# A vision tower on eight Trainium2 cores: spread weight loads, norm scaling moved behind the attention, other fillers

**Profile.** One profiled execution on the slowest core, in us unless ns is written; L12 is line 12 of the kernel. 1 busy time (PEld: TensorE's weight loads), 2 busy tenths in 40 slices (PEclk: granted clock), 3 DMA queues, 4 the chain that ended last, 5 costly groups with the idle time before them and its releaser, 6 DMA issues.

```text
span 239.3 us, 8738 instructions; the slowest of 8 cores (233.4 to 239.3 us)
## 1 busy us (share of the span) xinstructions
PE 217.7 (91%) x3878; PEld 141.7 (59%) x3878; DVE 157.2 (66%) x374; ACT 122.1 (51%) x243; POOL 106.0 (44%) x113
## 2 busy tenths in 40 slices
PE   8948999979987999998999999999996889999791
PEld 4638855546785565577855657875442564675361
DVE  7443748742575687638668763876975777876784
ACT  2342548742474787537668852856763503802130
POOL 8006183650088046404334650499998232632322
PEclk9995999985999999999999999999999988999997
DMA  3880008993046000000810000000000000000001
GB/s 66 267 228 28 3 0 240 255 344 146 3 134 266 3 3 3 4 3 3 290 65 3 1 5 3 4 3 3 3 3 0 0 3 0 0 4 0 0 3 22
DMA packets 3767, 14.42 MB, mean 60 GB/s; under 512 B 1012, under 2 KB 1457, under 8 KB 3602
## 3 DMA queue, kind: packets, MB, share of 16 engines
q1 hardware_dynamic: 3644, 13.77, 18.3%
q10 hardware_dynamic: 86, 0.09, 0.4%
HBM read 13.73 MB, written 0.13 MB: 58 GB/s over the span
## 4 chain that ended last, share of the span: by engine, by line
PE 68%; POOL 14%; DVE 9%; issue 5%; ACT 2%; DVEq 0%; POOLq 0%
PE banks_b L792 5%; PE banks_c L792 5%; PE banks_b L825 3%; PE banks_c L811 3%; PE banks_b L717 3%; PE banks_d L602 3%; PE banks_d L792 3%; PE banks_a L792 2%; PE banks_c L825 2%; PE banks_a L811 2%; PE banks_d L811 2%; PE banks_a L997 2%; PE banks_c L717 2%; POOL w_l L540 2%; PE banks_c L856 2%
## 5 line engine op out<-in xcount | busy, mean ns | idle before, releaser
L474 POOL CAST gs_h<-mode_products 128x384 f16<-128x384 f32 x18 | 9.0, 503 | 25.8 <-ACT mode_products L1088 25.8
L476 POOL TENSOR_TENSOR gs_l<-mode_products,gs_h 128x384 f16<-128x384 f32 x18 | 18.0, 998 | 1.4
L1053 ACT ACTIVATE s_block_diagonal<-s_spectrum 32x384 f32<-32x384 f32 x24 | 12.5, 523 | 9.1 <-DVE s_spectrum L1167 5.7
L602 PE MATMUL banks_b<-zeros 128*128 128x512 f16 x54 | 14.7, 402 | 0.0
L1105 ACT ACTIVATE s_block_diagonal<-banks_c 64x256 f16<-64x256 f32 x8 | 2.9, 376 | 22.6 <-PE banks_c L920 22.4
L1224 DVE SCALAR_TENSOR_TENSOR r_l<-banks_d,r_h 128x512 f16<-128x512 f32 x16 | 10.4, 686 | 5.3 <-ACT r_h L1078 5.2
L1224 DVE SCALAR_TENSOR_TENSOR r_l<-banks_b,r_h 128x512 f16<-128x512 f32 x16 | 10.3, 685 | 5.3 <-ACT r_h L1078 5.3
L454 POOL TENSOR_TENSOR q_full<-pack_rest,q_w_spread 128x1024 f32<-128x1024 f32 x3 | 5.8, 1928 | 17.1 <-PE banks_b L717 11.5
L1224 DVE SCALAR_TENSOR_TENSOR r_l<-banks_c,r_h 128x512 f16<-128x512 f32 x16 | 10.3, 685 | 4.4 <-ACT r_h L1078 4.4
L552 POOL TENSOR_TENSOR s_block_diagonal<-s_block_diagonal,minus_half 128x2 f32<-128x2 f32 x8 | 5.5, 694 | 16.7 <-DVE s_block_diagonal L1272 16.7
L1224 DVE SCALAR_TENSOR_TENSOR r_l<-banks_a,r_h 128x512 f16<-128x512 f32 x16 | 10.3, 685 | 4.0 <-ACT r_h L1078 4.0
(11 more groups left out here) (419 smaller groups left out, 751.7 us busy)
## 6 DMA issues: line engine op xcount, KB each, us to landing
mode_weights<-in_w_modes SPq DMA_DIRECT2D x12, 768.0 KB, 8.7
mode_weights<-in_split SPq DMA_DIRECT2D x1, 2024.0 KB, 7.8
head_acc<-in_x_head SPq DMA_DIRECT2D x8, 64.0 KB, 9.0
pack_half<-in_half SPq DMA_DIRECT2D x1, 312.0 KB, 10.9
pack_token<-in_token SPq DMA_DIRECT2D x1, 298.0 KB, 8.8
pack_last<-in_last SPq DMA_DIRECT2D x1, 256.0 KB, 8.2
pack_rest<-in_rest SPq DMA_DIRECT2D x1, 201.0 KB
pack_fwd<-in_fwd SPq DMA_DIRECT2D x1, 160.0 KB, 3.0
```

Source lines behind the costliest of these rows:

```text
L474: P.tensor_copy(y_spectrum(t, 0, n), t.g_full[n % 2]).then_inc(gp_high, 1)
L476: P.tensor_tensor(y_spectrum(t, 1, n), t.g_full[n % 2], y_spectrum(t, 0, n), ALU.subtract).then_inc(gp_low, 1)
L602: mm(bank, t.zeros[:].broadcast_to((128, 128)), t.zeros[:].broadcast_to((128, COLS)), start=True, stop=True)
L1053: A(placed(t, g, k), spread(t, g, k), cp).then_inc(bd_act, 1)
```

**Starting point.**

- time, median of 3 (lowest to highest): 240.55 us (240.37 to 241.46)
- the profiled execution: 241.12 us
- its span, slowest core; all cores: 239.3 us; 233.4 to 239.3 us
- mean granted TensorE clock, slowest core; all cores: 0.958; 0.958 to 0.984
- TensorE busy (share of the span): 217.7 us (91%)
- VectorE, ScalarE, GpSimd busy: 157.2, 122.1, 106.0 us
- the chain that ended last: PE 68%, POOL 14%, DVE 9%, issue 5%, ACT 2%
- moved by DMA: 14.42 MB

**Task.**

```python
def fourier_layer(x, fw_i):                 # four of these, M1 = M2 = 12, 32 channels, 64x64 points
    x_ft = jnp.fft.rfft2(x, s=(M, N), norm='ortho')
    lo = jnp.einsum('bixy,ioxy->boxy', x_ft[:, :, :M1, :M2], w_lo)
    hi = jnp.einsum('bixy,ioxy->boxy', x_ft[:, :, -M1:, :M2], w_hi)
    ...
    return jnp.fft.irfft2(out_ft, s=(M, N), norm='ortho')

h = conv1x1(concat(x, grid), p_w, p_b)      # the lift
for i in range(4):
    x1 = jax.nn.relu(conv1x1(fourier_layer(h, fw[i]), w1_w[i], w1_b[i]))
    h = h + conv1x1(x1, w2_w[i], w2_b[i])
h = conv1x1(jax.nn.relu(conv1x1(h, q1_w, q1_b)), q2_w, q2_b)        # 64 tokens of 64 values an image
h = h + retention(layernorm(h))     # (rope(Q) rope(K)^T * decay) V
h = h + moe0(layernorm(h))          # 8 experts, two picked, gelu
h = h + relu_attention(layernorm(h))    # relu(Q K^T, causal) V / count, Wo
h = h + moe1(layernorm(h))          # 8 experts, two picked, gelu
```

**Change tried.** The first group of layer 0's mode weights is issued at once, ahead of the wait for the lift's operands, and the two others behind that wait. The w1 weights have a pack of their own on ScalarE's queue; the remaining packs wait for the first mixing. The weights of a later layer are issued in halves of a group, one behind each unit of the layer before; the images, the token constants, the last layer's pack and the token weights go behind the last units of layers 0, 1 and 2. The norms ahead of the two attentions no longer multiply by the reciprocal deviation: the values are scaled by its square, and the attention's result by it once. The bias products of the experts have 128 rows in place of 33, of which the added ones are zero. The numbers of the fillers differ, two places are new, and the last sums of the second experts have another order.

```diff
-WARM_SHORT, WARM_NORM, WARM_ADD, WARM_EXPERTS = 2, 8, 16, 1
+WARM_SHORT, WARM_TURN, WARM_EXPERTS = 2, 3, 1
+WARM_HEAD, WARM_ADD, WARM_ROPE, WARM_SCORES = 4, 12, 5, 2
+WARM_NORM = (6, 10, 11)
...
-FWD = {"fwd_x_f": (128, 192), "ident": (128, 128)}
+FWD = {"fwd_x_f": (128, 192)}
...
+MIX1 = {"w1_r": (128, L * C), "b1_r": (64, L * C)}
...
-TOKEN = {"rope_cos": (128, D), ...
+TOKEN = {"ident": (128, 128), "rope_cos": (128, D), ...
...
-    t.b2hl = sb("b2hl", [33, 2, E * D], f16)
-    t.ones = sb("ones33", [33, 128], f16)
+    t.b2hl = sb("b2hl", [128, 2, E * D], f16)
+    t.ones = sb("ones", [128, 128], f16)
...  (SyncE: the loads)
+                def load_modes(l, g, half=None):
+                    own = slice(0, J4) if half is None else slice(2 * half, 2 * half + 2)
+                    at = g * 1536
+                    sp.dma_start(t.modes[l % 2][:, g, own].rearrange("p j x o -> p (j x o)"),
+                                 d["w_modes"][l * 128:(l + 1) * 128, at + 384 * own.start:at + 384 * own.stop]).then_inc(ld_modes[l % 2][g], 16)
+                def behind_unit(l, n):
+                    sp.wait_ge(u_ps, 2 * (l * OG + n + 1))
+
+                load_modes(0, 0)
                 sp.wait_ge(ld_lift, 48)
-                for g in range(KYG):
+                for g in (1, 2):
                     load_modes(0, g)
                 sp.dma_start(t.pack["comb"][:], d["comb"]).then_inc(ld_comb, 16)
+                sp.wait_ge(mix_ps, 1)
                 for n in ("rest", "head"):
                     sp.dma_start(t.pack[n][:], d[n]).then_inc(ld_rest, 16)
                 sp.dma_start(t.pack["half"][:], d["half"]).then_inc(ld_half, 16)
-                sp.wait_ge(u_ps, 2)
-                for g in range(KYG):
-                    load_modes(1, g)
...
-                for l in range(2, L):
+                for l in range(L - 1):
                     for g in range(KYG):
-                        sp.wait_ge(mix_ps, (l - 2) * GROUPS + KX3 * (g + 1))
-                        load_modes(l, g)
-                sp.wait_ge(mix_ps, 3 * GROUPS)
-                sp.dma_start(t.split, d["split"]).then_inc(ld_split, 16)
-                sp.wait_ge(ts["sum"], SUMS + 2 + 2 * STREAMS)
+                        for half in range(2):
+                            behind_unit(l, 2 * g + half)
+                            load_modes(l + 1, g, half)
+                    behind_unit(l, OG - 2)
+                    if l == 0:
+                        ...  (the images, 8 loads)
+                    elif l == 1:
+                        sp.dma_start(t.pack["token"][:], d["token"]).then_inc(ld_token, 16)
+                        behind_unit(l, OG - 1)
+                        sp.dma_start(t.pack["last"][:], d["last"]).then_inc(ld_last, 16)
+                    else:
+                        sp.dma_start(t.split, d["split"]).then_inc(ld_split, 16)
+                sp.wait_ge(ts["sum"], SUMS + 5)
...  (GpSimd)
-                pool.wait_ge(ld_rest, 32)
+                pool.wait_ge(ld_mix1, 16)
                 pool.wait_ge(w1_split, 3)
...
-                        P.tensor_tensor(t.rstd[...], t.var_eps[...], t.minus_half[:], ALU.pow).then_inc(ts["rstd"], 1)
+                        P.tensor_tensor(t.rstd[:, part], t.var_eps[:, part], t.minus_half[:], ALU.pow).then_inc(ts["rstd"], 1)
+                        if m % 2 == 0:
+                            pool.wait_ge(ts["rstd"], STREAMS * m + s + 1)
+                            P.tensor_tensor(t.inv_var[:, part], t.rstd[:, part], t.rstd[:, part], ALU.mult).then_inc(ts["inv"], 1)
...
-                pool.wait_ge(ts["prod"], E + 3)
-                P.tensor_tensor(t.prod[2][:, :, 0:D], t.prod[2][:, :, 0:D], t.prod[2][:, :, D:2 * D], ALU.add).then_inc(ts["pair"], 1)
...  (TensorE)
+                keep_warm(WARM_HEAD, G1)                        # ahead of the head's last product
-                    keep_warm(WARM_SHORT)
+                    keep_warm(WARM_TURN)                        # behind the transposes
-                    keep_warm(WARM_SHORT)
+                    keep_warm(WARM_SHORT if n else WARM_ROPE)   # behind Q, K and V
+                        if n + s == 0:
+                            keep_warm(WARM_SCORES)              # behind the first scores
-                    keep_warm(WARM_NORM)
+                    keep_warm(WARM_NORM[n + 1])                 # behind the attention
...
-                        mm(o, t.ones[:], t.b2hl[:, n, None, k * W:(k + 1) * W].broadcast_to((33, TILES, W)), start=True, stop=False)
+                        mm(o, t.ones[:], t.b2hl[:, n, None, k * W:(k + 1) * W].broadcast_to((128, TILES, W)), start=True, stop=False)
...  (ScalarE)
+                act.dma_start(t.pack["mix1"][:], d["mix1"]).then_inc(ld_mix1, 16)
...
-                    A(t.v, Q0[:, 0:TILES * D], cp).then_inc(ts["vc"], 1)
+                    act.wait_ge(ts["inv"], STREAMS * (n + 1))
+                    for k in range(TILES):
+                        last = A(t.v[:, D * k:D * k + D], Q0[:, D * k:D * k + D], cp, scale=t.inv_var[:, k:k + 1])
+                    last.then_inc(ts["vc"], 1)
...  (VectorE)
-                            V.tensor_tensor(t.tok[:, part], t.tok[:, part], GB[s][...], ALU.add).then_inc(ts["h"], 1)
+                            for k in range(ST):
+                                at = ST * s + k
+                                last = V.scalar_tensor_tensor(t.tok[:, at], GB[s][:, D * k:D * k + D], t.rstd[:, at:at + 1], t.tok[:, at], ALU.mult, ALU.add)
+                            last.then_inc(ts["h"], 1)
...
+                        if m % 2 == 0:
+                            deviate(m, s).then_inc(ts["x"], 1)      # x = tok - mean
                         V.tensor_scalar(t.var_eps[...], t.mv[...], EPS, None, ALU.add).then_inc(ts["var"], 1)
-                    for s in range(STREAMS):
+                    for s in range(STREAMS * (m % 2)):
...  (the last sums)
-                for k in range(E // 2):
+                for k in range(3):
                     last = weight(1, k)
                 dve.wait_ge(ts["prod"], last)
                 for i in range(2):
-                    ...  (prod[3] added in halves of two tiles)
-                for i, k in enumerate((0, 2)):
-                    ...  (prod[0] and prod[2] added)
+                    add_half(2, i)
+                dve.wait_ge(ts["pair"], 6)
+                add_half(0, 0)
+                last = weight(1, 3)
+                dve.wait_ge(ts["prod"], last)
+                for i in range(2):
+                    add_half(3, i)
```

More of the change, by code:

```diff
@@ L52 @@
 COMB = {"keep": (128, 128), "cross": (128, 128), "dc_y": (128, 128)}
-REST = {"w2_r": (128, 3 * C), "w1_r": (128, L * C), "b1_r": (64, L * C), "eye": (128, Y16), "eye_head": (128, Y32), "q2s": (128, 1), "q2b": (128, 1)}
+MIX1 = {"w1_r": (128, L * C), "b1_r": (64, L * C)}
+REST = {"w2_r": (128, 3 * C), "eye": (128, Y16), "eye_head": (128, Y32), "q2s": (128, 1), "q2b": (128, 1)}
 HEAD = {"q1a": (33, 128), "p0": (33, 1), "p12": (33, 3), "bias_s": (32, 5), "grid_l": (3, 256), "grid_r": (3, S),
@@ L61 @@
 LAST = {"inv_q_h": (128, 512), "inv_q_l": (128, 512)}
-TOKEN = {"rope_cos": (128, D), "rope_sin": (128, D), "mask0": (128, 128), "mask1": (128, 128), "wv1_l": (64, 128), "wo1": (64, D),
+TOKEN = {"ident": (128, 128), "rope_cos": (128, D), "rope_sin": (128, D), "mask0": (128, 128), "mask1": (128, 128), "wv1_l": (64, 128), "wo1": (64, D),
          "gate_b": (128, E), "b1_0": (128, E), "b1_1": (128, E // 2)}
 SPLIT = {"w64": (64, W64_N), "w2_0": (128, 512), "w2_1": (128, 512), "b2": (1, 2 * E * D)}
-PACKS = {"first": FIRST, "fwd": FWD, "comb": COMB, "lift": LIFT, "rows": ROWS, "rest": REST, "head": HEAD, "half": HALF, "last": LAST, "token": TOKEN, "split": SPLIT}
+PACKS = {"first": FIRST, "fwd": FWD, "comb": COMB, "lift": LIFT, "rows": ROWS, "mix1": MIX1, "rest": REST, "head": HEAD, "half": HALF, "last": LAST, "token": TOKEN, "split": SPLIT}
 PADDED_PACKS = ("rows", "lift")
@@ L251, in allocate @@
     t.stats, t.mv = view(TILES * 6).rearrange("p (t n) -> p t n", t=TILES), view(TILES * 2).rearrange("p (t n) -> p t n", t=TILES)
-    t.var_eps, t.rstd, t.row_max, t.row_sum = (view(TILES) for _ in range(4))
+    t.var_eps, t.rstd, t.row_max, t.row_sum, t.inv_var = (view(TILES) for _ in range(5))
     t.gate, t.prob, t.rest, t.top, t.picked, t.wgt = (view(TILES * E).rearrange("p (t e) -> p t e", e=E) for _ in range(6))
@@ L324, in build_program @@
         SUMS = 5
-        ld_first, ld_fwd, ld_lift, ld_rest, ld_half, ld_img, ld_comb = (sem(n + "_loaded") for n in ("first", "fwd", "lift", "rest", "half", "head_images", "turning"))
+        ld_first, ld_fwd, ld_lift, ld_mix1, ld_rest, ld_half, ld_img, ld_comb = (sem(n + "_loaded") for n in ("first", "fwd", "lift", "channel_mix", "rest", "half", "head_images", "turning"))
         ld_token, ld_split, ld_last = sem("token_constants_loaded"), sem("token_weights_loaded"), sem("last_layer_loaded")
@@ L350, in build_program @@
```

(70 more changed lines are left out.)

**Estimate beforehand.** TensorE's program was taken to bound the kernel, with most loss in layer 0. Loads 8.2 us, norms about 2, last sums 0.91 and clock half a microsecond summed to 11.6 us less: 229.0 us, range 225.0 to 233.0.

**Effect.** New time over old: 0.966, so faster.

The kernel takes 232.42 us (median of 4, 232.10 to 233.57) where the one before, beside it, took 240.71 us: a ratio of 0.966 (95% interval 0.962 to 0.970), 8.3 us less. The profiled execution took 232.59 us, with a span of 230.8 us. Executions in which one die ran longer at a lower clock, or which took over 1.5% longer than the kernel's fastest, are left out of all ratios and means.

What follows compares the result with a forecast made beforehand.

Steps and rivals of the forecast that it cites:

- The forecast of a gain: Whole kernel: 11.6 us less, to 229.0 us; chances 0.91 for faster, 0.04 for no change, 0.05 for slower.
- Gaps of TensorE are waits for its instructions, which come behind bulk loads: Layers 0 and 1: TensorE idles 3.86, 1.46 and 1.32 us, read as instruction loads queued behind bulk loads.
- Seven tenths of 11.7 us for the loads: Layers 0 and 1: 8.2 us counted as won by issuing loads in pieces, of 11.7 us to be won.
- Three gaps and two stretches at the low clock: Layers 0 and 1: gaps of 3.86, 1.46, 1.32 us; slow stretches about 2.6 and 2.5 us; together 11.7 us.
- two groups and the packs: Layer 0 near 14.9 us: loads still falling there after the change, so only seven tenths were counted.
- A third of the first burst early: Layer 0: a third of the first weight burst starts early; counted within the loads' 8.2 us, no separate size.
- 2 for the norms: Token part, ahead of each attention: the GpSimd power (0.70 us) and following multiplication go, about 2 us for both norms.
- 0.9 for the sums: Token part, end: the last sums lose four short additions in a row, 0.91 us.
- 0.5 by clock: Token part and experts: fillers and 128-row biases may give half a microsecond by clock.
- a little: Token part: unsized deduction from the norms' gain of about 2 us, for the sums made by tiles.
- The way to a slower kernel: Three layers: pieces meet instruction loads, two further gaps (1.46 us and 2.5 us of clock each), first remains: 243 us.

**Why the prediction was right, and where its sum was off.**

**The forecast of a gain.** 229.0 us was forecast, within 225.0 to 233.0, and 232.42 us came out, 8.3 us less than before where 11.6 us were expected. The cause of the gain is two halves of nearly equal weight, which add up: TensorE stands still less for its instructions and runs less at the low clock in layers 0 and 1, and the token part is shorter. With the new order of loads alone the kernel took 0.986 of the time before, 3.3 us less (1.4 to 5.1). With the new token part alone it took 0.984, 3.9 us less (2.8 to 5.0).

**Gaps of TensorE are waits for its instructions, which come behind bulk loads: right, and shown.** The two gaps in layer 0 (3.86 and 1.46 us on the slowest core before) name no releaser. The trace's DMA packets of the instruction queue hold 16,384 bytes each. On the slowest core before, one landed at 17.42 us and TensorE went on at 18.76; one landed at 50.72 and it went on at 52.31; after the change one landed at 17.33 and it went on at 18.74. It is each time 1.3 to 1.6 us from the landing to the next product. With 1.5 MB of layer 0's weights not loaded the packet started 2.5 us sooner on the mean of the cores, the gap was gone on all eight, and layer 0 fell from 45.5 to 42.7 us. It was no wait for those weights: the gap stands in the middle of a group, at the same product on every core. With 554 KB put where the DMA engines are idle, at layer 1's mixing, a gap of 0.62 to 0.98 us appeared on every core.

Waits for the weights themselves did exist, which the prediction did not count. Before the change four cores waited 0.5 to 2.3 us for the second group ahead of the 49th product; after it one did, for 0.6 us. On one of the four (engine, output, line, what it waited for, us):

```profile
PE banks_a L717 <- DMA mode_weights<-in_w_modes: 2.3, 1, 2.3
PE banks_b L717 <- issue: 1.8, 1, 1.8
```

The Trainium skill, "Runtime: NRT & Kernel Launch", section "Instruction fetch mechanics", states that instructions come in blocks of 16 KiB over a DMA queue of the sequencer, at a cost that is mostly hidden. The size agrees with the 16,384 bytes here. The cost is hidden in the units, where TensorE was busy for all of 17.81 us with the spread loads running, and not in the mixing. The Trainium skill's "DMA: Bandwidth & Descriptors", section "Queues, rings and completion order", says that a DMA engine takes turns between queues packet by packet. By that rule alone a packet would wait for little; the measured 2.5 us is more, and what holds it that long is not shown here.

**Seven tenths of 11.7 us for the loads: the term that was mis-sized.** Three gaps and two stretches at the low clock were added up to 11.7 us, and 8.2 us of them counted as won; with the new order of loads alone 3.3 us were measured. First, the 11.7 us were read from one execution's slowest core, and the low clock on it was an outlier: its layer 0 took 53.7 us where the mean of the cores was 49.9. The gaps were not. On the mean of the eight cores TensorE stood still for 3.4 us at the first mixing (0.7 of it for the weights), 1.5 us late in layer 0 and 0.8 us in layer 1, close to the 3.86, 1.46 and 1.32 us counted. But the clock was at its low level for 5.1 us of layer 0, and for 13.7 us on the slowest core, the only one on which it fell a second time. With half of 5.1 us to be had at the full clock, an estimate, 8.3 us stood to be won in place of 11.7. After the change the same terms are 2.1, 0 and 0.1 us and 1.7 us of low clock, so that 5.3 us of the 8.3 were won: the share of seven tenths was not far off, its base was. What was won and does not show in the time went to the third point and to the lift's later start, 1.0 us in these two executions.

Second, the gap at the first mixing stayed, 1.3 to 2.8 us. On four cores the clock was down behind it, 0.63 on the slowest, and layer 0 took 46.4 to 47.4 us; on the other four it stayed at 1.00, and layer 0 took 43.9 to 44.4 us. The prediction did name what still falls there, two groups and the packs, but the packs are no longer what holds the instructions: issued behind all the mixing, they left gaps of up to 2.6 us. Third, 0.6 us came on between layer 3's mixing and the head. It shows in each run with the new load order and not with the token part alone (35.6 to 36.1 against 35.1 us). A gap of 0.3 to 0.9 us stands at layer 3's mixing on every core after the change; before, one of 0.4 us on one core, elsewhere none above 0.2. The 2 MB of token weights, now issued behind layer 2's units, are not its cause: on each core they had landed 2.0 to 4.3 us before the instruction packet started. Why the packet comes late there stays open.

**A third of the first burst early: no gain.** The first of layer 0's three groups of weights is issued at once, to be off the DMA engines at the first mixing. With that group behind the lift's operands again the ratio was 0.961 (0.946 to 0.975), against 0.966 (0.962 to 0.970) with it early. Where the first products ran fast, the early group even held up the lift's last operand, for 0.7 to 1.7 us. What did help at the first mixing was that the packs went behind its first step and the w1 pack to another queue; the runs do not part the two. With the packs right behind the mode weights TensorE stood still there for 3.4 to 3.6 us on the mean of the cores (three kernels), with the packs behind the first step for 1.7 to 2.1 us (five kernels).

**The token part: right in size, 3.4 us forecast as 2 for the norms, 0.9 for the sums and 0.5 by clock; 3.4 us on the mean of the cores, otherwise made up.** That the sums agree is in part luck, as two terms that were missed, a loss and a gain, cancel. The norms did lose the power and the multiplication. At the full clock the way from the first of the head's last products to the first transposes fell from 4.17 to 3.09 us, 1.1 us, but four stretches behind (to the scores and to the experts, in both blocks) grew by 0.16, 0.16, 0.45 and 0.38 us on the mean of the cores, 1.15 us together, which the prediction called a little. The clock gave more than 0.5 us: that first stretch was 5.50 us on the mean before, at a clock of 0.54 on the core shown, and 3.60 us after, at 1.00 on the core shown: 1.9 us, 0.8 more than the norm's part. First one of the six cores with a low clock there before, then one of the five at the full clock after, by windows (us, busy us by engine, clock, DMA, GB/s):

```profile
178.56:184.87 6.31, 6.31 (x24) 4.13 (x25) 3.62 (x18) 2.33 (x5) 1.40 (x2) 0.54 0.00 0
```

```profile
178.33:181.42 3.09, 3.09 (x22) 2.39 (x23) 2.19 (x12) 2.34 (x5) 0.43 (x1) 1.00 0.00 0
```

From the first experts' first product to the next transposes 2.0 us went. Of these the norm is 0.8 on the slowest cores (from its statistics to the transposes 2.79 us before, 1.96 after); in the rest, a gain that the prediction did not count, the biases with 128 rows shorten an expert's turn on TensorE from 1.68 to 1.38 us; that was not run by itself. The last experts and sums gave 0.6 of the 0.9 us. How the fillers and the scaling share in the four longer stretches was not taken apart.

**The way to a slower kernel** (pieces spread over three layers meet instruction loads and open new gaps) did not come about in the units: no core has such a gap there after the change. The new gap is at layer 3's mixing. The 243 us given for this way do not add up from its own terms, as the longer fillers have no price.

**What to carry to other kernels.**

An idle TensorE with no releaser, at the same instruction on every core while the DMA engines are busy, was here a wait for its program: see when the instruction queue's packets start and land, and keep bulk loads out of stretches of short products. Size a gain by stretches over all cores; the slowest core of one execution shows its own bad luck as well as the kernel's cost. Pieces behind long products opened no gap in the units here; 1.5 MB ahead of short products cost 2.8 us of layer 0.

**What was not expected of the hardware.**

An instruction packet that has landed is of use only 1.3 to 1.6 us later: 17.42 to 18.76, 50.72 to 52.31, 17.33 to 18.74, and 61.22 to 62.67 us in layer 1, where no bulk load runs and 0.35 us of gap remains. The queue's 31 packets carry TensorE's 3890 products and as many weight loads, some 250 in one by division. Through short products these last less than 4 us (packets start at 60.33, 64.18 and 67.89 us), so little is left to hide a wait.

An expert's turn with a 33-row product between products with 128 took 0.30 us more than with 128 rows throughout: the loading unit was idle for 0.42 us ahead of the operand's load, which otherwise runs ahead.

The lift started at 7.3 to 7.6 us on four cores before and at 9.3 to 9.7 us on the others, with the same loads: sixteen early products took 1.48 us on the former and 2.66 to 2.73 us on the latter. A window of that stretch shows a clock of 1.00 on both, but the trace's clock records begin at 3.7 to 4.3 us on the former and only at 8.4 to 9.4 us on the latter, behind these products: there the 1.00 stands for no record. That the four others were at the low level until then is likely, and not shown.
